# Transposing token tiles with DMAs on ScalarE's queue instead of TensorE matmuls in a two-layer recurrent block

### What does this kernel compute?

```python
x = L0_attn_x                                   # (8, 4096, 1024) f32
# layer 0
xn = layernorm(x)
k, v = xn @ Wk.T, xn @ Wv.T
r = sigmoid(xn @ Wr.T)
# state recurrence over tokens: wkv = state + eu*kv; state = decay*state + kv
s = (r * scan(k * v, decay, eu)) @ Wo.T
g = silu((silu(xn @ wg.T) * (xn @ wu.T)) @ wd.T)   # int weights / 127, hidden size 3072
x = x + s * g
# layer 1
xn = layernorm(x)
diffs = xn[1:] - xn[:-1]
# every token sums over the 8 differences before it: each is normalised, compared with 512
# guidance vectors (softmax of twice the cosine), blended 0.6/0.4 with the weighted guidance,
# weighted by position and by tanh(2*|diff|), and divided by the sum of weights
s = trajectories(diffs, guidance)
g = silu(xn @ (ternary(weight) * scale).T)
x = x + s * g
```

### What does the change do?

The 96 turns of normalised tiles (32 of layer 0, 32 of layer 1) and of differences (32) are issued as transposing DMAs from SBUF to SBUF on ScalarE's queue; the matmuls, their PSUM evictions and their semaphores go. Each of the four tile positions gets a semaphore for every kind of turn. `eT` is laid out tile by tile, and `xn1T` has 16 columns ahead of the tokens where it had 8. The four guidance turns stay on TensorE. The fourth layer-0 normalisation of the next chunk moves ahead of the residuals, the four layer-0 turns are issued together ahead of the first `down_gate`, and the squares of the differences move one block later in `kvr`.

```diff
-XO = 8
+XO = 16
-    eT = sbt("eT", [128, DB, T], BF16)
+    eT = sbt("eT", [128, NT, DB, 128], BF16)
...
 # VectorE
         def ln0_apply(c, j):
             if j >= 2:
-                e.wait_ge(q["x0_tp"], 4 * c + j - 1)
+                e.wait_ge(x0t[j - 2], 16 * (c + 1))
...
         def ln1_apply(c, j):
             if j >= 2:
-                e.wait_ge(q["x1_tp"], 4 * c + j - 1)
+                e.wait_ge(x1t[j - 2], 16 * (c + 1))
...
         def diffs(c, j):
-            e.wait_ge(q["x1_ev"], 4 * c + j + 1)
+            e.wait_ge(x1t[j], 16 * (c + 1))
+            if c > 0:
+                e.wait_ge(q["dots_mm"], 4 * c)
+                e.wait_ge(et[j], 16 * c)
...
-        def dif_evict(c, j):
-            t = 4 * c + j
-            e.wait_ge(q["e_tp"], t + 1)
-            e.tensor_copy(dif[:, t % 5, :], pt[j % 2]).then_inc(q["dif_ev"], 1)
...
 # ScalarE
-        def x0_evict(c, j):
-            e.wait_ge(q["x0_tp"], 4 * c + j + 1)
-            e.copy(xn0T[:, :, j * 128:(j + 1) * 128], _r(pt[j % 2], "p (i t) -> p i t", i=DB)
-                   ).then_inc(q["x0_ev"], 1)
+        def x0_turn(c, j):
+            e.wait_ge(q["ap0_d"], 4 * c + j + 1)
+            if c > 0:
+                e.wait_ge(q["up_mm"], 24 * c)
+            e.dma_start_transpose(out=xn0T[:, :, j * 128:(j + 1) * 128], in_=xnt[j % 2][:]).then_inc(x0t[j], 16)
...
+        def x1_turn(c, j):
+            e.wait_ge(q["ap1_d"], 4 * c + j + 1)
+            if c > 0:
+                e.wait_ge(q["f1_mm"], 4 * c)
+                e.wait_ge(q["e_d"], 4 * c)
+                if j == 3:
+                    e.wait_ge(q["col_d"], c)
+            else:
+                e.wait_ge(q["wl_d"], 8)
+            a = XO + j * 128
+            e.dma_start_transpose(out=xn1T[:, :, a:a + 128], in_=xnt[j % 2][:]).then_inc(x1t[j], 16)
+
+        def e_turn(c, j):
+            t = 4 * c + j
+            e.wait_ge(q["e_d"], t + 1)
+            if t >= 5:
+                e.wait_ge(q["num_mm"], t - 3)
+                e.wait_ge(q["m2_a"], t - 4)
+            e.dma_start_transpose(out=_r(dif[:, t % 5, :], "p (b d) -> p b d", b=DB),
+                                  in_=_r(eT[:, j, :, :], "p b t -> p (b t)")).then_inc(et[j], 16)
...
 # ScalarE, kvr of chunk c, block eb
+                if c > 0 and eb < 2:
+                    x1_turn(L, 2 * eb)
                 e.wait_ge(q["r_mm"], n + 1)
...
                 if c > 0:
                     if eb < 2:
-                        x1_evict(L, 2 * eb)
-                        x1_evict(L, 2 * eb + 1)
-                    elif 3 <= eb < 5:
-                        square(L, 2 * eb - 6)
-                        square(L, 2 * eb - 5)
+                        x1_turn(L, 2 * eb + 1)
+                    elif eb < 4:
+                        e_turn(L, 2 * eb - 4)
+                        e_turn(L, 2 * eb - 3)
+                    elif eb < 6:
+                        square(L, 2 * eb - 8)
+                        square(L, 2 * eb - 7)
...
 # ScalarE, od of chunk c
             if more:
-                x0_evict(c + 1, 0)
-                x0_evict(c + 1, 1)
+                for j in range(NT):
+                    x0_turn(c + 1, j)
             for j in range(NT):
                 down_gate(c, 0, j)
```

More of the change, by code:

```diff
@@ L148, in build_fused @@
              "cl0", "cl1", "cl2", "cl3", "ld0", "ld1", "ld2", "ld3", "wb0", "wb1", "wb2", "wb3", "st0", "st1",
-             "x0_tp", "x1_tp", "e_tp", "k_mm", "v_mm", "r_mm", "gate_mm", "up_mm", "o_mm", "du_mm", "dn_mm",
+             "x0t0", "x0t1", "x0t2", "x0t3", "x1t0", "x1t1", "x1t2", "x1t3", "et0", "et1", "et2", "et3",
+             "k_mm", "v_mm", "r_mm", "gate_mm", "up_mm", "o_mm", "du_mm", "dn_mm",
              "den_mm", "dots_mm", "gw_mm", "num_mm", "f1_mm", "g_tp", "tot_mm",
-             "apre", "k_ev", "th_ev", "x0_ev", "x1_ev", "m2_a", "w_a", "sg_a", "exp_a", "g1_a", "s_ev", "g0_a",
+             "apre", "k_ev", "th_ev", "m2_a", "w_a", "sg_a", "exp_a", "g1_a", "s_ev", "g0_a",
              "gsq_a", "abs_a", "gt_ev",
              "dpre", "bs0_d", "bn0_d", "ap0_d", "t1_d", "x1_d", "bs1_d", "bn1_d", "ap1_d", "col_d", "kv_d",
-             "e_d", "dif_ev", "den_d", "mc_d", "rs_d", "mg_d", "gw_ev", "tg_d", "h_d", "scan_d", "wkv_d", "out_d",
+             "e_d", "den_d", "mc_d", "rs_d", "mg_d", "gw_ev", "tg_d", "h_d", "scan_d", "wkv_d", "out_d",
              "gnrm_d", "asum_d", "scl_d", "wp_d", "wl_d",
@@ L162, in build_fused @@
     st = [q["st0"], q["st1"]]
+    x0t, x1t, et = ([q[n + str(j)] for j in range(NT)] for n in ("x0t", "x1t", "et"))
     def unit_bf(u):
@@ L221, in build_fused @@
     xn1_flat = _r(xn1T[:], "p b t -> p (b t)").bitcast(F32)
-    eT_flat = _r(eT[:], "p b t -> p (b t)").bitcast(F32)
+    eT_flat = _r(eT[:], "p j b t -> p (j b t)").bitcast(F32)
     dif_flat = _r(dif[:], "p a d -> p (a d)").bitcast(F32)
@@ L391, in flip @@
             m.then_inc(q[done], 1)
[L393 to L421, removed]
         def den(c):
             e.wait_ge(q["w_a"], c + 1)
-            e.wait_ge(q["dif_ev"], 4 * c + 4)
+            if c > 0:
+                e.wait_ge(q["gw_ev"], 4 * c)
+            else:
+                e.wait_ge(q["gt_ev"], 4)
             o = ps[:, 5, 0:NT]
@@ L437, in dots @@
             if i == 0:
-                e.wait_ge(q["dif_ev"], 4 * c + 4)
+                e.wait_ge(q["e_d"], 4 * c + 4)
+                if c > 0:
+                    e.wait_ge(q["gw_ev"], 4 * c - 1)
+                else:
+                    e.wait_ge(q["scl_d"], 3)
             elif i == 1:
@@ L443, in dots @@
             for b in range(DB):
-                m = e.matmul(ps[:, 4 + i % 2, :], eT[:, b, i * 128:(i + 1) * 128], guid_nT[:, b, :],
+                m = e.matmul(ps[:, 4 + i % 2, :], eT[:, i, b, :], guid_nT[:, b, :],
                              start=(b == 0), stop=(b == DB - 1))
@@ L459, in f1 @@
                 e.wait_ge(q["wl_d"], 8)
-            e.wait_ge(q["x1_ev"], t + 1)
+            e.wait_ge(x1t[i], 16 * (c + 1))
             for b in range(DB):
@@ L489, in num @@
             e.wait_ge(q["mc_d"], t + 1)
+            e.wait_ge(et[i], 16 * (c + 1))
             for h2 in range(2):
@@ L505, in kvr @@
             if c == NCH:
-                for j in range(NT):
-                    x1_flip(c - 1, j)
                 f1(c - 1, 0, 0)
-                for j in range(NT):
-                    e_flip(c - 1, j)
                 f1(c - 1, 1, 2)
                 return
-            e.wait_ge(q["x0_ev"], 4 * c + 4)
+            for j in range(NT):
+                e.wait_ge(x0t[j], 16 * (c + 1))
             for eb in range(DB):
@@ L528, in kvr @@
                     m.then_inc(q[done], 1)
[L529 to L535, removed]
         def ug(c):
@@ L593, in ug @@
                             e.wait_ge(q["gt_ev"], gi - 1)
-                        else:
-                            e.wait_ge(q["x0_ev"], gi + 3)
                         flip(gi % 2, lambda b: xnt[gi % 2][:, b * 128:(b + 1) * 128], "g_tp")
@@ L624, in od @@
                     e.wait_ge(q["h_d"], 24 * c + 24)
-                elif c + 1 < NCH:
-                    x0_flip(c + 1, 3)
                 for v in range(3):
@@ L640, in od @@
                             m.then_inc(q["du_mm"], 1)
-                    if h2 == 0 and c + 1 < NCH:
-                        x0_flip(c + 1, v)
         e.wait_ge(q["ident"], 16)
-        for j in range(NT):
-            x0_flip(0, j)
         for c in range(NCH + 1):
@@ L667, in ln0_apply @@
             elif c > 1:
-                e.wait_ge(q["x1_tp"], 4 * (c - 2) + j + 3)
+                e.wait_ge(x1t[j + 2], 16 * (c - 1))
             e.wait_ge(q["r0_p"], 4 * c + j + 1)
@@ L690, in ln1_apply @@
             if j >= 2:
-                e.wait_ge(q["x1_tp"], 4 * c + j - 1)
+                e.wait_ge(x1t[j - 2], 16 * (c + 1))
             elif c + 1 < NCH:
-                e.wait_ge(q["x0_tp"], 4 * (c + 1) + j + 3)
+                e.wait_ge(x0t[j + 2], 16 * (c + 2))
+            else:
+                e.wait_ge(x1t[j + 2], 16 * c)
             e.wait_ge(q["r1_p"], 4 * c + j + 1)
@@ L698, in diffs @@
         def diffs(c, j):
-            e.wait_ge(q["x1_ev"], 4 * c + j + 1)
+            e.wait_ge(x1t[j], 16 * (c + 1))
+            if c > 0:
+                e.wait_ge(q["dots_mm"], 4 * c)
+                e.wait_ge(et[j], 16 * c)
             a = XO + j * 128
-            e.tensor_tensor(eT[:, :, j * 128:(j + 1) * 128], xn1T[:, :, a:a + 128], xn1T[:, :, a - 1:a + 127],
+            e.tensor_tensor(eT[:, j, :, :], xn1T[:, :, a:a + 128], xn1T[:, :, a - 1:a + 127],
                             ALU.subtract).then_inc(q["e_d"], 1)
-        def dif_evict(c, j):
-            t = 4 * c + j
-            e.wait_ge(q["e_tp"], t + 1)
-            e.tensor_copy(dif[:, t % 5, :], pt[j % 2]).then_inc(q["dif_ev"], 1)
         def kv(c, eb):
@@ L796, in kvr @@
                     diffs(L, j)
-                for j in range(NT):
-                    dif_evict(L, j)
                 return
```

(48 more changed lines are left out.)

### What does the profiler show before the change?

One profiled execution on the slowest core, in us unless ns is written; L12 is line 12 of the kernel. 1 busy time (PEld: TensorE's weight loads), 2 busy tenths in 40 slices (PEclk: granted clock), 3 DMA queues, 4 the chain that ended last, 5 costly groups with the idle time before them and its releaser, 6 DMA issues.

```text
span 1872.0 us, 25779 instructions; the slowest of 8 cores (1863.5 to 1872.0 us)
## 1 busy us (share of the span) xinstructions
PE 1775.6 (95%) x8894; PEld 827.4 (44%) x8894; DVE 727.1 (39%) x1247; ACT 522.2 (28%) x775; POOL 283.3 (15%) x623
## 2 busy tenths in 40 slices
PE   5995999999999989999999999999999999999976
PEld 2342444444444434444444444444444444444432
DVE  2261644433354243534335234443335434253233
ACT  2231232222332223232232223222233223323123
POOL 2100221121201221012101012002120121010022
PEclk9997999999999999999999999999999999999988
DMA  8997779999899976657544454444453453434401
GB/s 154 200 205 145 149 139 175 184 179 174 174 199 218 214 181 169 165 155 208 152 146 129 155 158 134 137 157 138 143 158 126 134 180 117 154 122 126 136 1 45
DMA packets 48222, 287.18 MB, mean 153 GB/s; under 512 B 5728, under 2 KB 6112, under 8 KB 25056
## 3 DMA queue, kind: packets, MB, share of 16 engines
q1 hardware_dynamic: 35856, 203.71, 34.4%
q0 software_dynamic: 12096, 81.79, 27.5%
q10 hardware_dynamic: 144, 0.03, 0.0%
HBM read 323.26 MB, written 44.04 MB: 196 GB/s over the span
## 4 chain that ended last, share of the span: by engine, by line
PE 88%; DMA 4%; DVE 3%; issue 2%; POOL 2%; ACT 1%; POOLq 0%; DVEq 0%; SPq 0%; ACTq 0%
PE ps L573 35%; PE ps L526 15%; PE ps L635 15%; PE ps L620 6%; PE ps L463 6%; PE ps L500 3%; PE ps L444 3%; PE ps L390 2%; DMA tg<-wlT 1%; DMA xb<-x 1%; DMA xn1T<-guid 1%; PE ps L495 1%; PE ps L491 1%; DVE bst L684 1%; POOL p_y L293 1%
## 5 line engine op out<-in xcount | busy, mean ns | idle before, releaser
L573 PE MATMUL ps<-xn0T,ring 128*128 128x512 bf16 x3072 | 687.9, 381 | 26.7 <-ACT sgt L1053 25.7
L573 PEld LDWEIGHTS ps<-xn0T,ring 128*128 128x128 bf16 x3072 | 299.9, 98 | 385.4 <-issue 33.8
L526 PE MATMUL ps<-xn0T,ring 128*128 128x512 bf16 x1536 | 340.0, 381 | 1.4 <-ACT xn0T L942 1.4
L635 PE MATMUL ps<-ring,h 128*128 128x512 bf16 x1536 | 336.4, 379 | 0.0
L837 DVE TENSOR_TENSOR h<-ps,sgt 128x512 bf16<-128x512 f32 x192 | 132.6, 691 | 502.0 <-PE ps L573 382.2
L1053 ACT ACTIVATE sgt<-ps 128x512 bf16<-128x512 f32 x192 | 114.7, 597 | 457.4 <-PE ps L573 456.3
L526 PEld LDWEIGHTS ps<-xn0T,ring 128*128 128x128 bf16 x1536 | 149.6, 98 | 178.0 <-issue 5.2
L635 PEld LDWEIGHTS ps<-ring,h 128*128 128x128 bf16 x1536 | 149.4, 98 | 176.3
L463 PE MATMUL ps<-wl_tern,xn1T 128*128 128x512 bf16 x512 | 117.2, 383 | 0.0
L620 PE MATMUL ps<-ring,trs 128*128 128x512 bf16 x512 | 114.3, 382 | 0.0
L712 DVE TENSOR_TENSOR kvs<-ps,kc 128x512 bf16<-128x512 f32 x64 | 44.2, 690 | 179.0 <-PE ps L526 179.0
(11 more groups left out here) (136 smaller groups left out, 1323.3 us busy)
## 6 DMA issues: line engine op xcount, KB each, us to landing
ring<-b_gu SPq DMA_DIRECT2D x60, 1024.0 KB, 5.9
ring<-w_gu POOLq DMA_DIRECT2D x36, 1024.0 KB, 16.7
ring<-b_kvr SPq DMA_DIRECT2D x40, 768.0 KB, 5.2
ring<-b_d SPq DMA_DIRECT2D x28, 1024.0 KB, 6.0
ring<-w_d POOLq DMA_DIRECT2D x20, 1024.0 KB, 11.7
ring<-w_kvr POOLq DMA_DIRECT2D x24, 768.0 KB, 9.4
out<-tg SPq DMA_DIRECT2D x32, 512.0 KB, 7.5
b_gu<-ring SPq DMA_DIRECT2D x12, 1024.0 KB, 13.8
```

The costliest lines, as they stand in the source:

```text
L526: m = e.matmul(ps[:, KVR_BANKS[n % 6], :], wv[:, k, i, :], xn0T[:, i, :], start=(i == 0), stop=(i == DB - 1))
L573: m = e.matmul(ps[:, (2 * hb + k) % 4, :], wv[:, hb % 2, k, i, :], xn0T[:, i, :], start=(i == 0), stop=(i == DB - 1))
L635: m = e.matmul(ps[:, j, :], h_sb[:, 8 * v + b, j * 128:(j + 1) * 128], wv[:, b, :], start=(v == 0 and b == 0), stop=(v == 2 and b == 7))
```

### How fast was the old version?

| what | before |
|---|---|
| time, median of 3 runs | 1875.98 us (lowest 1868.02) |
| the profiled execution: its own time; span of the slowest core | 1873.7 us; 1872.0 us |
| TensorE matmuls busy | 1775.6 us (95%) |
| VectorE / ScalarE / GpSimd busy | 727.1 / 522.2 / 283.3 us |
| granted TensorE clock, mean of the cores | 0.983 to 0.986 of full speed |
| chain that ended last | TensorE 88%, DMA 4%, VectorE 3% |
| DMA queues: SyncE's and the like / GpSimd's, share of 16 engines | 34.4% / 27.5% |

### What happened to the run time?

The edit cost 11.5% of the run time.

The changed kernel takes 2096.8 us (median of 5 runs, lowest 2079.0) against 1873.2 us (median of 5 runs): the ratio is 1.1155, with a 95% interval of 1.1095 to 1.1215. It is slower by 11.6%. The ratio leaves out the runs in a slower state, which either kernel has now and then and in which some cores show a lower granted clock.

What follows compares the result with a forecast made beforehand. The prediction took TensorE, busy 95% of the span, as the bound. From 1876 us it took off 78 of gain and added 15 for early stages, 6 for the start and 8 for the tail: 1827 us, range 1787 to 1915.

Steps and rivals of the forecast that it cites:

- the slack of the key/value stage: Key/value/receptance stage: transposing DMAs stay hidden up to about 6 us of landing; beyond that every us costs 2 us a stage.
- The second step: Landing time of a transpose, estimated from weight-load rows: 4 to 7 us late, 8 to 10 us in the first three stages.
- The path that it described: Key/value/receptance stage: two buffers put two landings in a row before VectorE's product of block 2, whose bank TensorE wants.
- The gain: On TensorE: 58 us of removed transposing matmuls plus 19.6 us idle for second-layer normalised tiles, about 78 us possible.
- The start and the tail: Start pays about one landing, 6 us; the idle tail pays three landings less three flips, 8 us.
- The forecast of the other side: Transpose pieces queue behind weight packets: landing 16 us, each of seven stages stalls 20 us, about 1960 us; slower: 0.27.

### Why was the prediction wrong?

The prediction was 1827 us, with a chance of 27% for slower by over 2%; the time is 2097 us.

**The main cause, with its number.** The layer-0 transposes are issued from ScalarE's in-order queue in the output/down stage, and they land late because they share the 16 DMA engines with weight traffic, by far the most with GpSimd's casting loads of the first chunks. Of the 223 us lost on the slowest core, 165 us went in the first seven of these stages. With the layer-0 turns alone put back on TensorE, the kernel took 1922.9 us. With all 96 transposes kept and the weights of all chunks but the first loaded plainly by SyncE instead of cast by GpSimd and written back, it took 1900.4 us; with those weights not loaded at all, 1869.3 us, a transpose then landing in 3.1 us. The casting loads with their write-backs account for about 212 us: from the second chunk's key/value stage to the end the changed kernel takes 1810 us, the one with plain loads 1597 us, the kernel before 1629 us. These are the slowest cores; as means of the eight cores they are 1767, 1585 and 1626 us. So beside plain loads the change gains over this stretch, and beside casting loads it loses.

**The step that failed: where a late landing is paid.** The prediction worked out the slack of the key/value stage alone (a landing of up to 6 us is hidden, two landings stand in a row beyond that) and never asked the same of the output/down stage. There the chain is: two buffers for four tiles, so the third and fourth tile wait for the first two landings; ScalarE, whose instructions run in order, stands at their transposes; its down gates and the evictions of the second attention half stand behind; TensorE runs out of PSUM banks. It could be read from the diff, since all four layer-0 turns were put ahead of the first down gate. With the first three landings at 18 to 33 us in the seventh of these stages, ScalarE stood for 37 us and TensorE for 18 us. Part of that is a cost the prediction had at nothing: the issue. Undisturbed it takes 1.25 us of ScalarE's queue, but the four transposes took 18 us to issue in the seventh stage and 56.5 us in the second, where ScalarE stood for 82.5 us.

**The second step: the landing was priced from loads of other shapes.** The prediction took 4 to 7 us late and 8 to 10 us in the first chunks, from rows of weight loads: 768 KB in 5.2 us or 9.4 us. The transposes move a third of that per DMA but in packets of about 250 bytes (101,520 packets for 25.2 MB), and their landing spread from 3.0 to 78.4 us. Late, in the key/value stages, the estimate held: 3.1 to 4.8 us in the seventh chunk, no stall, 41.4 us a stage instead of 46.2. In the third chunk the median there was 20.6 us, and the key/value stages of the second, third and fourth chunk lost 66 us together, where the prediction had 15 us. The path that it described is the right one there: with the layer-0 turns back on TensorE, VectorE waited 19.8 and 18.7 us for two landings in a row in the third chunk, and TensorE 27 us for the bank.

**The gain was overrated.** The prediction had 78 us: 58 us of transposing matmuls and 19.6 us of TensorE's idle time for the second layer's normalised tiles. Of that idle time 7.6 us lay in the tail, which got only 1.3 us shorter. What these matmuls and waits cost on the path is read from stages without stalls: 46.2 to 41.4 us in a late key/value stage and 57.0 to 55.2 us in an output/down stage, 6.6 us a chunk and about 46 us in seven. The kernel without weight loads gained 60 us from the second chunk on, part of it because nothing else was loaded.

**The start and the tail.** The start lost 13 us on the slowest core, where 6 were forecast. The tail lost nothing: 132.2 us after 133.5, where 8 us were forecast; no weights are loaded while its transposes run, and a transpose lands in 3.0 to 3.9 us.

**The forecast of the other side** had the right kind of cause, transposes that land late beside weight traffic, but spread evenly: 16 us in all seven key/value stages. Its mechanism, small pieces that queue behind weight packets, fits the records of single packets. Without weight loads 99.8% of the transposing packets of 256 bytes took under 0.1 us (median 0.018 us). Beside casting loads alone, in the first output/down stage of the same run, 595 of 4,096 took 0.5 to 3 us, and these made up 33 of the 39 us that all of them took of the 16 engines. A casting packet of 8 KB there has a median of 0.62 us, so it looks as if a small packet is often held for one or more of them. The runs show a late landing mostly in the first half and mostly paid in the output/down stage.

**Order or traffic.** With only the third and fourth layer-0 turn moved behind the second attention evictions, the ratio to the kernel before was 1.0896 instead of 1.1155. The output/down stages of the fifth to seventh chunk came back from 61 to 76 us to 55.2 us, so there the order alone recovers the loss, as the lack of weight loads did in the old order. In the first four a turn landed after up to 67 us, and the next stage waited for it. The theory that the order explains most of the loss fell on this run.

**The clock as an amplifier.** While TensorE stood in the second output/down stage the granted clock fell to 0.50 of full speed, the 1.2 GHz level. In the seventh, 16 output-projection matmuls just after the wait took 6.57 us against 3.62 us for 15 before it, which adds about 2.7 us to that stall, an estimate from these two rows. The mean granted clock went from 0.983 to 0.926 on the slowest cores. The clock does not cause the stalls: in the second stage it was still 1.00 in the 10 us before TensorE stood, and fell to 0.60 and 0.50 in the 20 us after.

**One set of DMA engines.** On the page "DMA: Bandwidth & Descriptors", section "Issuing engines are not separate DMA queues", the Trainium skill says that DMAs from the scalar, sync or gpsimd engine run on the same 16 DMA engines and interleave with each other. The runs agree: the same turns on the same queue land in 3.1 us without weight loads, in 16.6 us (median) in the second output/down stage with plain loads, and in up to 78.4 us there with casting loads.

**What stays open.** The run with plain loads took away the casting loads and the write-backs together. Casting loads alone are enough: in the run without weights from the second chunk on, the first output/down stage had only casting loads and its four transposes on the DMA engines, the transposes landed after 9.7 to 49.4 us, and TensorE waited 36.0 us. How much the write-backs add later was not separated. Nor does a run tell what it is about the casting loads: beside casting, they come from GpSimd's queue and read more from HBM (323 MB in the changed kernel, 269 MB with plain loads, which moreover read one and the same megabyte). The slowing is mutual: in that first stage the casting loads of the down weights landed after a median of 30.3 us, in the kernel before after 9.4 us. In the changed kernel's second one, 17 of 640 casting packets took over 3 us, up to 15.4 us; in the kernel before, the longest in the first took 2.8 us. Why packets are held that long, and the DMA engines fall to 18 to 46 GB/s for much of that second stage, is not explained by a run.

### What carries over to other kernels?

Moving work from a full TensorE to DMAs pays only where the landing fits the slack of every stage that waits for it: work out that slack for each stage and each in-order queue that would stand at the DMA, not for one, and count the issue as time of the issuing engine. A DMA that waits for a buffer freed by an earlier DMA should not stand in an engine's order ahead of evictions that TensorE needs. And the landing of a small-packet DMA is to be measured beside the traffic that it will meet, since here it ran from 3 to 78 us by what else was in flight.

### What did the runs show of the hardware?

- A transposing DMA of 256 KB from SBUF to SBUF takes 1,056 packets (its queue's 101,520, less 144 that the kernel before has there too, over 96), 1.25 us of ScalarE's queue to issue, and lands after 3.1 us when little else moves.
- Its time on the DMA engines depends on what is in flight. Without weight loads, from the third chunk to the seventh (1068 us, 60 transposes), its queue took 8.0% of the 16 engines' time, which makes 1.42 us for each transpose, or 184 GB/s for its 0.26 MB. In the changed kernel it took 15.5% of 2095.2 us, 3.4 us each, or 78 GB/s. In the first output/down stage of the run without later weights, where only casting loads were beside it, it took 56.8% of 70 us, 9.9 us each.
- On the page "DMA: Bandwidth & Descriptors", section "Latency and other measured facts", the Trainium skill gives 261 GB/s as the effective bandwidth of a DMA transpose with a non-contiguous middle dimension. The 184 GB/s measured here without weight loads is below that, and for this shape the measurement decides.
- Beside casting loads single packets are held: transposing packets of 256 bytes, with a median of 0.018 us, took 0.5 to 3 us in 15% of cases in a stage with casting loads alone, and in 0.1% without weight loads.
- Beside casting loads the issue itself stalls: single transposes held ScalarE's queue for up to 31.3 us in the second output/down stage, and for 27.5 us in the first one of the run without later weights, where only casting loads were beside them.
